# Norms of a transformer stack on one Trainium2 core: centred tokens multiplied unscaled, the reciprocal deviation applied afterwards

## The chip, the cores and the metric

The kernel runs on one core of a Trainium2 chip. Its engines are TensorE (PE), VectorE (DVE), ScalarE (ACT) and GpSimd (POOL); SyncE (SP) issues the transfers from memory. They run side by side and wait for each other on semaphores that the kernel writes by hand. The metric is the device time of one execution in microseconds (us), the median of several runs; less is better.

## What is computed

The kernel is a stack of six blocks on 8 sequences of 64 tokens with 512 features. Each block adds to x a function of the layer norm of x (no learned scale or shift):

```python
x = x + _L0_xattn_ref(_layernorm(x, axis=-1), ctx_512, ...)   # stage A
x = x + _L0_attn_ref(_layernorm(x, axis=-1), ...)             # stage B
x = x + _L0_ffn_ref(_layernorm(x, axis=-1), ...)              # stage C
x = x + _L1_xattn_ref(_layernorm(x, axis=-1), ctx_512, ...)   # stage D
x = x + _L1_attn_ref(_layernorm(x, axis=-1), ...)             # stage E
x = x + _L1_ffn_ref(_layernorm(x, axis=-1), ...)              # stage F
```

The change touches B and D. In B (self attention, 16 heads of 32) queries, keys and values are products of the normed tokens; queries and keys are turned by position (`x * cos + x_rot * sin`) before the scores. In D (cross attention, 16 heads) only the queries come from the tokens:

```python
q_hk = (hidden_q @ Wq.T).reshape(Bv, Sv, H, K)
q_big = jnp.einsum('bshk,hkq->bshq', q_hk, w_kc_q)
q_big = _apply_rope(q_big, sin_q[None, :, None, :], cos_q[None, :, None, :])
q_r = jnp.einsum('bshq,hqr->bhsr', q_big, W_qr)
scores = jnp.einsum('bhsr,bhlr->bhsl', q_r, k_r)
```

All of these are linear in the token, so a factor per token (the reciprocal deviation of the norm) may be applied at any later point before the softmax, and to the values before they are mixed.

## The kernel before

The 512 tokens lie in the free dimension, the 512 features as four tiles f of 128 partitions: `x`, `xc` (centred), `sq` (squares) are 128 x 4 x 512 in f32. A product with both operands kept to f32 precision is made of three fp32r products (lines 958 to 960): every operand is split into a high part (a cast to fp32r) and a low part (the rest, made by the helper `low`, line 2331). `xn` holds both parts of the normed tokens; `wpair` those of the weights.

Weights come as one stream of chunks. SP loads chunk n into one of two `landing` slots when chunk n - 2 has been split (`load`, line 609); POOL splits it into `wpair` (lines 673 and 676) when PE is done with chunk n - 2; PE waits for the split (`chunk_ready`). All of SP's transfers go out on one queue in the order of the code.

The norm before (`layer_norm`, one function on each engine): PE multiplies a sum of the feature tiles by a matrix of 1/512 (lines 996 to 1003), so the mean of each token stands on all partitions. DVE subtracts it (line 2339) in four steps of two tiles by half of the tokens. ACT squares the first half of the tokens (line 1845), DVE the second (line 2346). Meanwhile PE runs filler products (`keep_going`, line 980), then sums the squares over the features (line 1020). ACT makes the reciprocal deviation by a logarithm and an exponential (lines 1851 and 1854) into `rstd`, DVE multiplies `xc` by it (line 2354), ACT casts the high part (line 1859), DVE subtracts for the low part, and PE starts with the projections in the order in which these parts come (`normal_tiles`, lines 1055 to 1060), in five groups (`NORMAL_GROUPS`).

In stage B the first chunk gives the first query and key tile, the next two chunks the values of all heads in four groups of 128 tokens each (line 1213 and on); between the two the first queries and keys are turned (`rope_products`, line 1220). Only when ACT has copied all values (line 1886) do the first scores run (line 1102).

In stage D the first two chunks give the states of heads 0 and 1 (the second of them for half of the tokens after the first is whole), and then head by head: three query tiles (`head_queries`), which DVE turns by position (lines 2746 to 2770), the rotary products of the head before (line 1469), the states of the head after the next (`head_states`), and the latent queries of the head before (line 1482), which ACT copies into `big` (line 2020). Before the stage the last output tiles of C are added to x in halves (`add_half_pair`, line 2408). SP waits for all of these additions, then issues four large transfers for stage D (rotary weights of 2 and of 12 heads, the key tables `rope_k`, the context `kv` of batch 0; lines 616 to 628), and only then the weight chunks of head 1. With the last heads POOL splits the first queries and keys and rotates the context of batch 1 (`context_steps`, lines 702 to 725); PE transposes the rotated context into keys (line 1431) from the first unit on. A loop over the other batches follows.

## Time and profile before

| | |
|---|---|
| median of 3 runs | 1333.03 us (1332.7 to 1337.58) |
| profiled execution, its own time (span) | 1330.8 us |
| PE busy | 1305.3 us, 98% |
| DVE, ACT, POOL busy | 907.9, 634.2, 654.1 us |
| chain that ended last | PE 90%, DVE 5%, ACT 3% |

The span runs from the first to the last instruction; a run's time holds some 2 us more. Busy times of PE are modelled to the end of each product, so successive products overlap in the table; what counts is when they start. A releaser named behind an idle time is what ended it.

### The profile page before, as it was taken

How to read it: one execution, taken by the hardware profiler on the slowest of the kernel's cores; microseconds unless marked ns; L12 is line 12 of the kernel's file. 1: busy time of each engine (PE TensorE's matmuls, PEld its weight loads, DVE VectorE, ACT ScalarE, POOL GpSimd, SP SyncE). 2: the span in 40 equal slices, each digit the busy share in tenths (PEclk: the TensorE clock that was granted, in tenths of full speed). 3: DMA queues.
4: the chain of work that ended last, by engine and by line, in shares of the span. 5: the costliest groups of instructions: out<-in, count | busy, mean ns of one | idle time of the engine just before them, and what ended most of it. 6: DMA issues, size and time to landing. Idle time of an engine off the chain costs nothing.

```text
span 1330.8 us, 22030 instructions
## 1 busy us (share of the span) xinstructions
PE 1305.3 (98%) x8543; PEld 1076.1 (81%) x8549; DVE 907.9 (68%) x1429; ACT 634.2 (48%) x1310; POOL 654.1 (49%) x480
## 2 busy tenths in 40 slices
PE   8999999999999998999999999999999999999999
PEld 5677778778876665999999999999778888767887
DVE  6556766659768886877778777777456777563222
ACT  4524443253343345666666666666234456632111
POOL 3342577768847657043153153200555656635664
PEclk9999999999999999999999999999999999999999
DMA  4111233322343220000000001000231122212222
GB/s 171 50 64 50 64 87 95 87 80 88 95 157 106 62 62 27 27 1 26 24 4 27 1 27 39 21 1 11 72 108 64 65 80 67 93 40 88 95 95 79
DMA packets 31618, 83.16 MB, mean 62 GB/s; under 512 B 3488, under 2 KB 5664, under 8 KB 31264
## 3 DMA queue, kind: packets, MB, share of 16 engines
q1 hardware_dynamic: 31520, 81.81, 19.1%
q8 instruction: 67, 1.10, 0.3%
q14 instruction: 31, 0.25, 0.1%
HBM read 80.75 MB, written 1.05 MB: 61 GB/s over the span
## 4 chain that ended last, share of the span: by engine, by line
PE 90%; DVE 5%; ACT 3%; issue 1%; POOL 0%; DMA 0%; SPq 0%; POOLq 0%; DVEq 0%
PE psum L958 25%; PE psum L959 23%; PE psum L960 23%; PE psum L1538 7%; PE psum L1482 1%; PE psum L1469 1%; PE psum L1055 1%; PE psum L1431 1%; PE psum L1020 1%; PE psum L1056 1%; PE psum L1060 1%; DVE xc L2339 1%; PE psum L1738 1%; PE psum L1712 1%; PE psum L1725 1%
## 5 line engine op out<-in xcount | busy, mean ns | idle before, releaser
L673 POOL TENSOR_SCALAR wpair<-landing 128x1024 fp32r<-128x1024 f32 (+4 forms) x114 | 97.3, 854 | 357.2 <-PE psum L960 214.2
L958 PE MATMUL psum<-xn,wpair 128*128 128x512 f32 x548 | 222.3, 406 | 0.4 <-POOL wpair L676 0.4
L676 POOL TENSOR_TENSOR wpair<-landing,wpair 128x1024 fp32r<-128x1024 f32 (+4 forms) x114 | 213.9, 1876 | 9.5
L959 PE MATMUL psum<-xn,wpair 128*128 128x512 f32 x548 | 216.1, 394 | 0.0
L960 PE MATMUL psum<-xn,wpair 128*128 128x512 f32 x548 | 215.9, 394 | 0.0
L2331 DVE TENSOR_TENSOR expo_t<-psum,expo_t 128x512 fp32r<-128x512 f32 (+1 forms) x224 | 144.4, 651 | 74.3 <-ACT expo_t L2100 70.6
L2100 ACT CAST expo_t<-psum 128x512 fp32r<-128x512 f32 (+1 forms) x224 | 124.1, 564 | 115.5 <-PE psum L1538 115.5
L958 PE MATMUL psum<-expo_t,kv_pair 128*128 128x256 f32 (+1 forms) x416 | 133.6, 321 | 0.2 <-DVE expo_t L2331 0.2
L1538 PE MATMUL psum<-const,expo 128*128 128x128 f32 (+1 forms) x832 | 127.6, 273 | 0.9 <-DVE expo_t L2331 0.6
L958 PEld LDWEIGHTS psum<-xn,wpair 128*128 128x128 f32 x548 | 103.3, 188 | 30.6 <-issue 6.7
L796 POOL TENSOR_TENSOR wpair<-landing,wpair 128x512 fp32r<-128x512 f32 x80 | 122.2, 1528 | 6.7
L960 PEld LDWEIGHTS psum<-xn,wpair 128*128 128x128 f32 x548 | 103.2, 188 | 25.7
L2810 DVE TENSOR_REDUCE part_max<-psum 128x1 f32<-128x804 f32 x126 | 120.3, 986 | 3.8 <-PE psum L960 1.8
L959 PEld LDWEIGHTS psum<-xn,wpair 128*128 128x128 f32 x548 | 103.4, 189 | 22.3
L959 PE MATMUL psum<-expo_t,kv_pair 128*128 128x256 f32 (+1 forms) x416 | 116.8, 281 | 0.0
L960 PE MATMUL psum<-expo_t,kv_pair 128*128 128x256 f32 (+1 forms) x416 | 116.8, 281 | 0.0
L958 PE MATMUL psum<-kv_t,q_pair 128*128 128x402 f32 x256 | 98.4, 384 | 3.2 <-ACT expo L2093 1.8
L702 POOL TENSOR_TENSOR kv_turn<-kv,rope_k 128x832 f32<-128x832 f32 x7 | 13.8, 1977 | 178.1 <-DMA kv<-in_ctx 178.1
L1538 PEld LDWEIGHTS psum<-const,expo 128*128 128x128 f32 (+1 forms) x832 | 96.0, 140 | 2.3 <-DVE expo_t L2331 1.1
L793 POOL TENSOR_SCALAR wpair<-landing 128x512 fp32r<-128x512 f32 x80 | 58.5, 731 | 68.2 <-issue 67.8
L959 PE MATMUL psum<-kv_t,q_pair 128*128 128x402 f32 x256 | 88.7, 346 | 0.0
L960 PE MATMUL psum<-kv_t,q_pair 128*128 128x402 f32 x256 | 88.2, 344 | 0.0
(347 smaller groups left out, 3017.9 us busy)
## 6 DMA issues: line engine op xcount, KB each, us to landing
landing<-in_weights SPq DMA_DIRECT2D x60, 512.0 KB, 3.3
landing<-in_weights SPq DMA_DIRECT2D x103, 256.0 KB, 2.6
kv<-in_ctx SPq DMA_DIRECT2D x8, 832.0 KB, 4.4
landing<-in_weights SPq DMA_DIRECT2D x15, 320.0 KB, 2.9
landing<-in_weights SPq DMA_DIRECT2D x16, 192.0 KB, 2.3
rotary_w<-in_rotary SPq DMA_DIRECT2D x1, 1920.0 KB, 7.4
rope_k<-in_rope_k SPq DMA_DIRECT2D x1, 1664.0 KB, 10.9
const<-in_constants SPq DMA_DIRECT2D x1, 1184.0 KB, 8.8
```

What stands on the lines that cost most here:

```text
L673: pool.tensor_scalar(wpair[:, slot, 0, 0:width], landing[:, slot, 0:width], 1.0, 1.0, ALU.mult, ALU.mult).then_inc(chunk_high, 1)
L676: pool.tensor_tensor(wpair[:, slot, 1, 0:width], landing[:, slot, 0:width], wpair[:, slot, 0, 0:width].bitcast(F32), ALU.subtract).then_in ...
L702: pool.tensor_tensor(kv_turn[:, :, 0:half], kv[:, :, half:CD], sin[:, :, 0:half], ALU.mult)
L793: pool.tensor_scalar(quarter_part(q, 0), quarter(landing, q), 1.0, 1.0, ALU.mult, ALU.mult).then_inc(chunk_high, 1)
L796: pool.tensor_tensor(quarter_part(q, 1), quarter(landing, q), quarter_part(q, 0).bitcast(F32), ALU.subtract).then_inc(chunk_split, 1)
L958: pe.matmul(out, w(0), act(0), start=start, stop=False)
L959: pe.matmul(out, w(0), act(1), start=False, stop=False)
L960: return pe.matmul(out, w(1), act(0), start=False, stop=stop)
L1538: mm = pe.transpose(bank(k_bank)[0:rows, at:at + P], expo[:, k % 2, r, t * P:t * P + rows], constant("ident"))
L2100: act.copy(expo_t[0:rows, q % 4, 0, 0:width], bank(k_bank)[0:rows, 0:width]).then_inc(exp_t_high, 1)
L2331: return dve.tensor_tensor(out, value, high.bitcast(F32), ALU.subtract)
L2810: dve.tensor_reduce(part_max[:, r, half:half + 1], psum[:, first:first + 2, 0:402], mybir.AxisListType.XY, ALU.max).then_inc(max_part, 1)
```

## The change

For the norms of stages B and D (k = 1 and 3, `RAW`) the centred tokens are cast and split directly, in four groups (`RAW_GROUPS`), and multiplied unscaled. The squares (all on ACT now) are taken behind the casts; DVE adds the four tiles of squares into one, so that PE needs one f32 product (`raw_variance`) in place of sixteen of half the width. ACT makes the reciprocal deviation from it (`raw_deviation`). In stage B it is multiplied into the tables of sine and cosine (`scaled_tables`), and four transposes on PE (`turn_scale`) bring it to one value per token and partition, by which ACT scales the values while it copies them. In stage D it goes to `query_scale`, and POOL multiplies the latent queries in `big` by it, a batch at a time (`scale_queries`). The rope products of stage B move into the second half of the values. The later tile of stage D goes to bank 5. Filler products in these two norms are four instead of six. Some semaphores are merged.

```diff
+            def scale_queries(b, first, end, latents=None):
+
+                if latents is not None:
+                    pool.wait_ge(q_lat_in, latents)
+                heads = big[:, bass.ds(XH * S * b + first * S, (end - first) * S)].rearrange("p (h s) -> p h s", s=S)
+                scale = query_scale[:, bass.ds(S * b, S)].unsqueeze(1).broadcast_to([P, end - first, S])
+                pool.tensor_tensor(heads, heads, scale, ALU.mult).then_inc(queries_scaled, 1)
...
+                        if head == 12:
+                            pool.wait_ge(raw_scale, SCALE_BEFORE[3] + 2)
+                            scale_queries(0, 0, 8, 8 + 1)
...
+                scale_queries(0, 8, XH, XH + 1)
+                scale_queries(1, 0, XH)
                 pool.wait_ge(keys_low, 4)
                 whole(context_steps(1, 1, False))
...
+                        scale_queries(2 * i + j, 0, XH)
                         whole(context_steps(2 * i + j, j, True))
...
-        LN_BANKS = ((6, 4, 5), (1, 2, 7), (6, 7, 2)) + ((0, 1, 2),) * 3
+        LN_BANKS = ((6, 4, 5), (2, 7, 7), (6, 7, 2), (1, 3, 2)) + ((0, 1, 2),) * 2
+        RAW = (1, 3)
+        RAW_GROUPS = ((0, 0, 2), (0, 2, 4), (1, 0, 2), (1, 2, 4))
+        SCALED_AT = {1: rstd, 3: query_scale}
...
+            def raw_norm(k):
+
+                summed_means(k)
+                keep_going(LN_BANKS[k][1], 4)
+
+            def raw_variance(k, k_bank):
+
+                pe.wait_ge(raw_sums, SUMS_BEFORE[k] + 3)
+                pe.matmul(bank(k_bank), mean_w[:, :], sq[:, 0, :], start=True, stop=True).then_inc(raw_products, 1)
...
+                def turn_scale():
+
+                    pe.wait_ge(raw_scale, SCALE_BEFORE[1] + 2)
+                    for g in range(G):
+                        mm = pe.transpose(bank(7)[:, g * P:(g + 1) * P], rstd[:, g * P:(g + 1) * P], constant("ident"))
+                    mm.then_inc(raw_products, 1)
+
                 for c in range(2):
                     chunk_ready(BB + 1 + c)
-                    if c:
-                        rope_products(0)
                     for g in range(G):
                         mm = all_values((BB + 1 + c) % 2, g, lambda part, k: xn[:, part, k, :], 2, 2 * c, c == 1, 3)
                         if c == 1 and g < G - 1:
                             mm.then_inc(v_done, 1)
-                    mm.then_inc(chunk_used, 1)
+                        if c == 0 and g == G - 1:
+                            mm.then_inc(chunk_used, 1)
+                            turn_scale()
+                        if c == 0 and g == 0:
+                            raw_variance(1, 7)
+                        if c == 1 and g == 1:
+                            rope_products(0)
+                mm.then_inc(chunk_used, 1)
...
-                             [(bank(6), slot_tile((DB + 1) % 2, 0), chunk_used)])
+                             [(bank(5), slot_tile((DB + 1) % 2, 0), chunk_used)])
...
+                    if h == 1:
+                        raw_variance(3, 7)
...
+            def raw_norm(k):
+
+                def high(group):
+                    half, first, end = RAW_GROUPS[group]
+                    act.wait_ge(ln_centred, 4 * k + group + 1)
+                    act.copy(xn[:, 0, first:end, HALVES[half]], xc[:, first:end, HALVES[half]]).then_inc(ln_high, 1)
+
+                def squares(group):
+                    half, first, end = RAW_GROUPS[group]
+                    act.activation(sq[:, first:end, HALVES[half]], xc[:, first:end, HALVES[half]], ACT.Square
+                                   ).then_inc(raw_squared, 1)
+
+                act.preload_act_table_set("natural_log_exp_and_others")
+                high(0)
+                high(1)
+                squares(0)
+                high(2)
+                squares(1)
+                high(3)
+                squares(2)
+                squares(3)
+
+            def raw_deviation(k, k_bank):
+
+                to = SCALED_AT[k]
+                act.wait_ge(raw_products, PRODUCTS_BEFORE[k] + 1)
+                act.activation(to[:, :], bank(k_bank), ACT.Ln, bias=eps[:, 0:1]).then_inc(raw_scale, 1)
+                act.wait_ge(raw_scale, SCALE_BEFORE[k] + 1)
+                act.activation(to[:, :], to[:, :], ACT.Exp, scale=-0.5).then_inc(raw_scale, 1)
...
-                    act.copy(v_tok[:, g, :], bank(3 * stage + g)).then_inc(v_in, 1)
+                    if stage:
+                        act.activation(v_tok[:, g, :], bank(3 + g), ACT.Copy, scale=value_scale[:, g:g + 1]
+                                       ).then_inc(v_in, 1)
+                    else:
+                        act.copy(v_tok[:, g, :], bank(g)).then_inc(v_in, 1)
...
-                layer_norm(1)
+                raw_norm(1)
+                raw_deviation(1, 7)
+                act.wait_ge(raw_products, PRODUCTS_BEFORE[1] + 2)
+                act.copy(value_scale[:, :], bank(7).rearrange("p (g t) -> p g t", g=G)[:, :, 0]).then_inc(raw_scale, 1)
+                act.wait_ge(raw_scale, SCALE_BEFORE[1] + 3)
...
+                    act.wait_ge(queries_scaled, (1 if k < 2 else 2) if 8 * i + k < 4 else 2 * i + k // 4 + 2)
...
-                act.preload_act_table_set("exp_and_others")
...
+                    if h == 1:
+                        raw_deviation(3, 7)
                     if h:
                         rotary_queries_in(h - 1)
                     if h < XH - 2:
                         states_high(h + 2)
                     if h:
                         latent_queries_in(h - 1)
+                    if h == 2:
+                        act.preload_act_table_set("exp_and_others")
                     if h == XH - 3:
-                        act.wait_ge(q_lat_in, 8 + 1)
...
+            def raw_norm(k):
+
+                def centre(group):
+                    half, first, end = RAW_GROUPS[group]
+                    cols = HALVES[half]
+                    mean = bank(LN_BANKS[k][2 * half if k == 3 else 0])[:, cols].unsqueeze(1).broadcast_to([P, 2, T // 2])
+                    dve.tensor_tensor(xc[:, first:end, cols], x[:, first:end, cols], mean, ALU.subtract
+                                      ).then_inc(ln_centred, 1)
+
+                def raw_low(group):
+                    half, first, end = RAW_GROUPS[group]
+                    dve.wait_ge(ln_high, rounded_before(k) + group + 1)
+                    low(xn[:, 1, first:end, HALVES[half]], xc[:, first:end, HALVES[half]],
+                        xn[:, 0, first:end, HALVES[half]]).then_inc(ln_low, 1)
+
+                if k == 3:
+                    add_half_pair(1, 0)
+                    dve.wait_ge(ln_mean, MEANS_DONE[k] - 1)
+                    dve.wait_ge(x_ready, 4 * k - 1)
+                else:
+                    dve.wait_ge(ln_mean, MEANS_DONE[k])
+                    dve.wait_ge(x_ready, 4 * k)
+                centre(0)
+                centre(1)
+                if k == 3:
+                    raw_low(0)
+                    add_half_pair(1, 1)
+                    dve.wait_ge(ln_mean, MEANS_DONE[k])
+                    dve.wait_ge(x_ready, 4 * k)
+                    centre(2)
+                else:
+                    centre(2)
+                    raw_low(0)
+                raw_low(1)
+                centre(3)
+                raw_low(2)
+                raw_low(3)
+
+            def raw_squares(k, half):
+
+                dve.wait_ge(raw_squared, 4 * raws(k) + 2 * half + 2)
+                cols = HALVES[half]
+                dve.tensor_tensor(sq[:, 0:2, cols], sq[:, 0:2, cols], sq[:, 2:4, cols], ALU.add).then_inc(raw_sums, 1)
+
+            def raw_square_sum(k):
+
+                dve.wait_ge(raw_sums, SUMS_BEFORE[k] + 2)
+                dve.tensor_tensor(sq[:, 0, :], sq[:, 0, :], sq[:, 1, :], ALU.add).then_inc(raw_sums, 1)
...
+            scaled_cos, scaled_sin = sq[:, 2, :], sq[:, 3, :]
+
+            def scaled_tables():
+
+                dve.wait_ge(raw_scale, SCALE_BEFORE[1] + 2)
+                for n, (to, table) in enumerate(((scaled_cos, "cos_b"), (scaled_sin, "sin_b"))):
+                    dve.tensor_tensor(by_batch(to), by_batch(rstd[:, :]), over_batches(constant(table)), ALU.mult
+                                      ).then_inc(raw_sums, 1)
+                dve.wait_ge(raw_sums, SUMS_BEFORE[1] + 5)
+
             def rope_parts(f):
 
                 for side, (out, raw) in enumerate(((q_t[:, :], q_raw), (k_t[:, 0, :], k_raw))):
                     dve.wait_ge(chunk_used, b_chunk(f) + 1) if side else dve.wait_ge(q_done, f + 1)
                     if f:
                         dve.wait_ge(scores, FT + f)
-                    for to, table in ((out, "cos_b"), (raw[:, :], "sin_b")):
-                        dve.tensor_tensor(by_batch(to), by_batch(bank(side)), over_batches(constant(table)),
-                                          ALU.mult).then_inc(rope_steps, 1)
+                    for to, table in ((out, scaled_cos), (raw[:, :], scaled_sin)):
+                        dve.tensor_tensor(to, bank(side), table, ALU.mult).then_inc(rope_steps, 1)
...
-                layer_norm(1)
+                raw_norm(1)
+                raw_squares(1, 0)
+                raw_squares(1, 1)
+                raw_square_sum(1)
+                scaled_tables()
...
                 states_low(0)
+                raw_squares(3, 0)
                 states_low(1)
+                raw_squares(3, 1)
+                raw_square_sum(3)
```

Where the instructions stand now, at three places. First, DVE at the norm of stage D, from the first addition of the last half pair (`x<-x,psum`) on. Before:

```order
L2408 TENSOR_TENSOR x<-x,psum 128x2x256
L2339 TENSOR_TENSOR xc<-x,psum 128x2x256 [waits x_ready,ln_mean]
L2339 TENSOR_TENSOR xc<-x,psum 128x2x256
L2408 TENSOR_TENSOR x<-x,psum 128x2x256
L2339 TENSOR_TENSOR xc<-x,psum 128x2x256 [waits x_ready,ln_mean]
L2339 TENSOR_TENSOR xc<-x,psum 128x2x256
L2346 TENSOR_TENSOR sq<-xc 128x2x256 [waits ln_centred]
```

The same place on DVE after; `xn<-xc,xn` is a low part, which waits for ACT's cast:

```order
L2555 TENSOR_TENSOR x<-x,psum 128x2x256
L2490 TENSOR_TENSOR xc<-x,psum 128x2x256 [waits x_ready,ln_mean]
L2490 TENSOR_TENSOR xc<-x,psum 128x2x256
L2437 TENSOR_TENSOR xn<-xc,xn 128x2x256 [waits ln_high]
L2555 TENSOR_TENSOR x<-x,psum 128x2x256
L2490 TENSOR_TENSOR xc<-x,psum 128x2x256 [waits x_ready,ln_mean]
L2437 TENSOR_TENSOR xn<-xc,xn 128x2x256 [waits ln_high]
L2490 TENSOR_TENSOR xc<-x,psum 128x2x256
L2437 TENSOR_TENSOR xn<-xc,xn 128x2x256 [waits ln_high] x2
```

A low part with its wait now stands between the centring of the first half and the second addition to x, for which SP waits.

Second, PE in head 1 of stage D, from the last of its three query tiles on (`turned,rotary_w` are the rotary products of head 0). Before:

```order
L958 MATMUL psum<-hk_pair,wpair 128x512 [waits q_rotated]
L959 MATMUL psum<-hk_pair,wpair 128x512
L960 MATMUL psum<-hk_pair,wpair 128x512
L1469 MATMUL psum<-turned,rotary_w 64x512 [waits q_rotated,rotary_loaded_0]
L1469 MATMUL psum<-turned,rotary_w 64x512
```

The same place on PE after:

```order
L999 MATMUL psum<-hk_pair,wpair 128x512 [waits q_rotated]
L1000 MATMUL psum<-hk_pair,wpair 128x512
L1001 MATMUL psum<-hk_pair,wpair 128x512
L1092 MATMUL psum<-sq,mean_w 128x512 [waits raw_sums]
L1532 MATMUL psum<-turned,rotary_w 64x512 [waits q_rotated,rotary_loaded_0]
L1532 MATMUL psum<-turned,rotary_w 64x512
```

The variance product stands between the query tiles and the rotary products.

Third, POOL behind the last head of stage D (`kv_t` are the low parts of the first keys, `kv_turn<-kv,rope_k` opens the rotation of batch 1). Before:

```order
L734 TENSOR_TENSOR kv_t<-kv_turn,kv_t 128x449 [waits keys_high]
L737 TENSOR_TENSOR kv_t<-kv_turn,kv_t 128x1
L702 TENSOR_TENSOR kv_turn<-kv,rope_k 128x13x64 [waits ctx_loaded,keys_low]
L703 TENSOR_TENSOR kv_turn<-kv,rope_k 128x13x64
L707 TENSOR_TENSOR kv<-kv,rope_k 128x1664 [waits kv_step]
L711 TENSOR_TENSOR kv<-kv,kv_turn 128x1024 [waits kv_step]
```

The same place on POOL after:

```order
L741 TENSOR_TENSOR kv_t<-kv_turn,kv_t 128x449 [waits keys_high]
L744 TENSOR_TENSOR kv_t<-kv_turn,kv_t 128x1
L785 TENSOR_TENSOR big<-big,small 128x512 [waits q_lat_in]
L785 TENSOR_TENSOR big<-big,small 128x1024
L709 TENSOR_TENSOR kv_turn<-kv,rope_k 128x13x64 [waits ctx_loaded,keys_low]
L710 TENSOR_TENSOR kv_turn<-kv,rope_k 128x13x64
```

Two scalings now stand ahead of the rotation, and the first of them waits for the latent queries of the last head.

## Rows read from the trace of the kernel before

**Rows 1.** The page's first part: busy us (share of span) xinstructions of each engine.

```profile
PE 1305.3 (98%) x8543; PEld 1076.1 (81%) x8549; DVE 907.9 (68%) x1429; ACT 634.2 (48%) x1310; POOL 654.1 (49%) x480
```

**Rows 2.** Timeline of PE, stage B's norm: start, us, line, xcount [idle before <-releaser].

```profile
61.95 1.88 PE L1003 MATMUL psum<-x,mean_w 128*128 128x512 f32 x4
63.88 1.24 PE L980 MATMUL psum<-zero_b 128*128 128x512 bf16 x5
...
69.27 0.44 PE L1055 MATMUL psum<-xn,wpair 128*128 128x256 f32 x1
...
75.53 0.39 PE L958 MATMUL psum<-wpair,xn 128*128 128x512 f32 x1
75.76 0.39 PE L959 MATMUL psum<-wpair,xn 128*128 128x512 f32 x1
```

**Rows 3.** Timelines of DVE and ACT, the same stretch.

```profile
63.87 2.48 DVE L2339 TENSOR_TENSOR xc<-x,psum 128x512 f32<-128x512 f32 x4 [0.69 <-PE psum L1003]
66.39 1.75 DVE L2346 TENSOR_TENSOR sq<-xc 128x512 f32<-128x512 f32 x2
...
64.59 1.23 ACT L1845 ACTIVATE sq<-xc 128x512 f32<-128x512 f32 x2 [5.92 <-DVE xc L2339]
```

**Rows 4.** Timeline of PE, stage D's norm and heads 0 and 1.

```profile
392.17 0.47 PE L1055 MATMUL psum<-xn,wpair 128*128 128x256 f32 x1
...
399.20 0.49 PE L958 MATMUL psum<-hk_pair,wpair 128*128 128x512 f32 x1 [0.41 <-POOL wpair L676]
...
404.57 0.50 PE L958 MATMUL psum<-hk_pair,wpair 128*128 128x512 f32 x1 [0.20 <-POOL wpair L676]
...
406.57 0.50 PE L958 MATMUL psum<-hk_pair,wpair 128*128 128x512 f32 x1 [0.34 <-DVE turned L2770]
```

**Rows 5.** Timelines of DVE and ACT, stage D's norm.

```profile
386.47 1.28 DVE L2339 TENSOR_TENSOR xc<-x,psum 128x512 f32<-128x512 f32 x2
387.68 0.68 DVE L2408 TENSOR_TENSOR x<-x,psum 128x512 f32<-128x512 f32 x1
...
387.20 1.23 ACT L1845 ACTIVATE sq<-xc 128x512 f32<-128x512 f32 x2 [7.69 <-DVE xc L2339]
```

**Rows 6.** DMA issues, 380 to 430 us (KB, us to landing); POOL's timeline there.

```profile
rotary_w<-in_rotary SPq DMA_DIRECT2D x1, 1920.0 KB, 7.4
rope_k<-in_rope_k SPq DMA_DIRECT2D x1, 1664.0 KB, 10.9
...
kv<-in_ctx SPq DMA_DIRECT2D x1, 832.0 KB, 12.5
...
402.91 0.51 POOL L673 TENSOR_SCALAR wpair<-landing 128x384 fp32r<-128x384 f32 x1 [1.80 <-DMA landing<-in_weights]
```

**Rows 7.** Stretches: busy of PE, PEld, DVE, ACT, POOL; clock, DMA, GB/s. PE's timeline.

```profile
1005.00:1006.00 1.00, 1.00 (x7) 1.00 (x7) 0.18 (x2) 0.00 (x0) 0.81 (x1) 0.66 0.00 0
...
1008.00:1009.00 1.00, 1.00 (x5) 0.76 (x4) 0.94 (x2) 0.99 (x2) 0.00 (x0) 0.63 0.52 209
...
1328.00:1330.00 2.00, 0.00 (x0) 0.00 (x0) 0.25 (x1) 0.00 (x0) 0.00 (x0) 0.90 0.55 208
...
1006.61 0.63 PE L960 MATMUL psum<-xn,wpair 128*128 128x512 f32 x1
1007.04 0.63 PE L958 MATMUL psum<-xn,wpair 128*128 128x512 f32 x1
```

**Rows 8.** Timelines of POOL, ACT and PE, from stage D's last head to the first unit.

```profile
516.08 1.95 POOL L702 TENSOR_TENSOR kv_turn<-kv,rope_k 128x832 f32<-128x832 f32 x1 [0.98 <-DMA kv<-in_ctx]
...
523.87 2.34 POOL L711 TENSOR_TENSOR kv<-kv,kv_turn 128x1024 f32<-128x1024 f32 x1
...
520.75 0.59 ACT L2020 COPY big<-psum 128x512 f32<-128x512 f32 x1 [0.63 <-PE psum L1482]
...
533.57 0.60 PE L1431 MATMUL psum<-const,kv 128*128 128x128 f32 x4
```

**Rows 9.** Timeline of POOL, the rotation of batch 2.

```profile
564.25 1.98 POOL L702 TENSOR_TENSOR kv_turn<-kv,rope_k 128x832 f32<-128x832 f32 x1 [30.89 <-DMA kv<-in_ctx]
```

More of the change, by code:

```diff
@@ L874, in perceiver_stack, with raws, plains, rounded_before @@
         MEANS_DONE = (1, 2, 3, 5, 6, 7)
-        LN_BANKS = ((6, 4, 5), (1, 2, 7), (6, 7, 2)) + ((0, 1, 2),) * 3
+        LN_BANKS = ((6, 4, 5), (2, 7, 7), (6, 7, 2), (1, 3, 2)) + ((0, 1, 2),) * 2
+        RAW = (1, 3)
+        RAW_GROUPS = ((0, 0, 2), (0, 2, 4), (1, 0, 2), (1, 2, 4))
+        SCALED_AT = {1: rstd, 3: query_scale}
+        def raws(k):
+            return sum(1 for j in range(k) if j in RAW)
+        def plains(k):
+            return k - raws(k)
+        def rounded_before(k):
+            return 5 * plains(k) + 4 * raws(k)
+        def groups_of(k):
+            return RAW_GROUPS if k in RAW else NORMAL_GROUPS
         def b_chunk(f):
@@ L1015, in square_sums @@
                 if half and k:
-                    pe.wait_ge(ln_squared_late, 2 * (k - 1) + pair + 1)
+                    pe.wait_ge(ln_squared_late, 2 * (plains(k) - 1) + pair + 1)
                 else:
-                    pe.wait_ge(ln_squared, 2 * k + 2 * min(k, 1) + 2 * half + pair + 1)
+                    pe.wait_ge(ln_squared, 2 * plains(k) + 2 * min(k, 1) + 2 * half + pair + 1)
                 for f in (2 * pair, 2 * pair + 1):
@@ L1047, in normal_tiles @@
             def normal_tiles(k, tiles, later=()):
-                for group, (half, first_f, end_f) in enumerate(NORMAL_GROUPS):
+                for group, (half, first_f, end_f) in enumerate(groups_of(k)):
                     now = tiles if half else [*tiles, *later]
-                    pe.wait_ge(ln_high, 5 * k + group + 1)
+                    pe.wait_ge(ln_high, rounded_before(k) + group + 1)
                     for out, weights_of, _ in now:
@@ L1410, in _ @@
             if runs("D"):
-                layer_norm(3)
+                raw_norm(3)
                 def head_states(h):
@@ L2024, in states_high @@
                     act.wait_ge(chunk_used, (DB + h if h < 2 else DB + 2 * h - 1) + 1)
-                    act.copy(hk_pair[:, h % 2, 0, :], bank(6 if h == 1 else 0)).then_inc(hk_high, 1)
+                    act.copy(hk_pair[:, h % 2, 0, :], bank(5 if h == 1 else 0)).then_inc(hk_high, 1)
                 def moved_halves(h):
@@ L2335, in centre @@
                 def centre(half):
-                    k_bank = LN_BANKS[k][2 * half if k == 3 else 0]
-                    mean = bank(k_bank)[:, HALVES[half]].unsqueeze(1).broadcast_to([P, 2, T // 2])
+                    mean = bank(LN_BANKS[k][0])[:, HALVES[half]].unsqueeze(1).broadcast_to([P, 2, T // 2])
                     for pair in range(2):
@@ L2351, in normalise @@
                     cols = HALVES[half]
-                    dve.wait_ge(ln_rstd, 2 * k + half + 1)
+                    dve.wait_ge(ln_rstd, 2 * plains(k) + half + 1)
                     tiles = xc[:, first:end, cols]
@@ L2733, in states_low @@
                     dve.wait_ge(hk_high, h + 1)
-                    low(hk_pair[:, h % 2, 1, :], bank(6 if h == 1 else 0), hk_pair[:, h % 2, 0, :]).then_inc(hk_low, 1)
+                    low(hk_pair[:, h % 2, 1, :], bank(5 if h == 1 else 0), hk_pair[:, h % 2, 0, :]).then_inc(hk_low, 1)
                 def two_tiles(ap):
```

66 lines of the change are left out of this document (32 added, 34 removed).

## The prediction

> **What bounds the kernel now.** I read the page's first line, then the timelines of the two norms that the change touches, then the queues that feed the stages behind them. TensorE (PE) is busy for 1305.3 of 1330.8 us [rows 1]; no other engine comes near. So only two things can shorten the run: fewer products on PE, or shorter waits of PE, and both are to be looked for inside the two norms.
>
> In the self attention's norm the last mean products (four records, two f32 products) start at 61.95 and last 1.88 us. Filler products follow from 63.88, then the square sums, and the first real product (line 1055) starts at 69.27; the value products start at 75.53 [rows 2]. So 5.4 us lie between the means and the first projection, and the 48 projection products take 6.26 us. The reader is to see who works meanwhile: VectorE (DVE) centres four tiles from 63.87 in 2.48 us, 0.62 us each, ScalarE (ACT) squares the first two from 64.59 in 1.23 us, also 0.62 us each [rows 3]. The input of a cast is thus ready where ACT starts its first square. In the cross attention's norm the first projection starts at 392.17, the first head's query products at 399.20, the second head's at 404.57 after a short wait for POOL, with a stall of 0.34 us for DVE at 406.57 [rows 4].
>
> **The change part by part.** All is counted against the profiled execution, whose own time is its span of 1330.8 us; the median of the runs shown, 1333.03 us, is 2.2 us above, and I carry that over.
>
> *Self attention, start.* Now ACT casts the centred pair as soon as it is centred. It did its first square at 64.59 [rows 3]; a cast in that place ends near 65.2, and PE starts at about 65.25 instead of 69.27: -4.0 us. The block of 48 products then runs at the pace of DVE, which must also make the low parts: four centrings and four subtractions, about 0.62 us each. POOL is splitting weights there, and a DVE operation on SBUF alone is slowed by it: the two squares at 66.39 took 1.75 us instead of 1.23 [rows 3]. The first two low parts meet that. I let the block take 6.5 us instead of 6.26: +0.2.
>
> *Self attention, what is put back.* One f32 product for the variance, a 512-column one as the means, 0.9 us by half of 1.88 [rows 2]. [...] The logarithm, the exponential and two scaled tables (four operations of 0.6 to 0.7 us) have five groups of value products as cover and cost nothing; if that cover were gone it would be 2.6 us. [...] Moving the rope products by two value groups costs nothing: DVE is done with the rotated parts by then. Sum: -4.0 + 0.2 + 0.9 + 0.5 = -2.4 us, from -3.1 (no slowing, transposes nearly free) to -1.6.
>
> *Cross attention, start.* By the same count DVE centres at 386.47, ACT starts at 387.20 [rows 5], and PE can start at 387.9 instead of 392.17: 4.3 us earlier. POOL and PE carry that through the first head: its queries start at 394.9 instead of 399.20, and the 5.2 us of products up to 404.57 end at 400.1.
>
> *Cross attention, where it goes.* The second head's query weights are the next thing. POOL split them at 402.91, released by the DMA, not by PE [rows 6]. Ahead of that transfer on SP's queue stand four large ones (rotary weights in two parts, key tables, context), issued when the last half pair is added to x. They land strictly in the order of issue: the second rotary part 7.4, the tables 10.9, the context 12.5 us after issue [rows 6]; the context is the smallest of the three and lands last, although the four go out back to back on one queue. So the head's weights land when the pile is through, however early they are asked for. And the pile starts later: the new order puts a low part, which waits for ACT's cast, ahead of the addition of the second half pair. The addition ran at 387.68, directly after the second centring; now it waits for the cast (387.20 + 0.62) and the subtraction, and runs at 388.5: +0.8 us. PE starts the second head at 405.4 instead of 404.57, after an idle time of 5.3 us. The 4.3 us are gone, and 0.8 more.
>
> [...]
>
> In that second head stands the new variance product, whose inputs were ready long before: +0.9 us on the path. The 0.34 us stall for DVE goes, as DVE has had 5 us to catch up; nothing else is late there: -0.3. Together +0.8 + 0.9 - 0.3 = +1.4 us.
>
> *The clock.* At the kernel's end PE has no product from 1328 to 1330, and the granted clock over that stretch is 0.90: it fell to 0.50 for the last 0.4 us of it [rows 7]. An idle time of 5.3 us is more than twice as long. [...] I expect one such stretch at 405: +1.6 us, from 0 (the clock holds) to 2.1.
>
> [...]
>
> *Queries scaled on POOL.* The first scaling, behind the twelfth head's splits, takes half of the 2.34 us that a 1024-element operation took at 523.87 [rows 8]; POOL has pauses there and PE is a head ahead. The two behind the first keys are different. They wait for the last head's latent queries, which ACT copied at 520.75 + 0.59, and the rotation of batch 1's context, which started at 516.08 on its DMA, is queued behind them. Its first keys were complete at 523.87 + 2.34 = 526.2, and PE turned them at 533.57 [rows 8], a reserve of 7.4 us. Now: 521.4 + 1.2 + 2.3 = 524.9, plus the same 10.1 us, 535.1. PE waits 1.6 us: from 0.8 (a scaling at half the price) to 3.4 (half as dear again). The six scalings in the loop stand in POOL's wait for the next context, 30.89 us in the first case [rows 9]; 2.3 us in it cost nothing.
>
> *The rest* (semaphores merged, the fourth norm's bank numbers, the exponential's table loaded two heads later into a pause of ACT) has no work on PE's path: nothing.
>
> Sum: -2.4 + 1.4 + 1.6 + 1.6 = +2.2 us; 1330.8 + 2.2 = 1333.0 in the profile, 1335.2 as a median. A measurement of this kernel can tell 0.5%, 6.7 us, from no change, so this is no difference.
>
> **The rivals.**
> 1. *The pile of transfers is not in the way* (the small transfer overtakes it, or less of it is left). Then the cross attention keeps its 4.3 us, pays 0.9 for the variance and has no idle time and no low clock: -2.4 - 4.3 + 0.9 + 1.6 = -4.2, 1328.9 us. Against it: the order of landing [rows 6]. For it: POOL was ready for these weights 1.80 us before they came, and that wait alone does not tell queueing from a slow trip.
> 2. *The reserve of batch 1's keys suffices*, because the scaling is cheaper than the 1024-element addition or PE comes later to them by the low clock's knock-on. Then +0.6, 1333.6 us. For it: the margin is 1.6 of 9 us. Against: both ends move with the last head.
> [...]
> 4. *The early start is not had*: the casts or low parts come late, so that both norms begin as before. Then the self attention pays 1.4, the cross attention 0.9, the scaling 1.6, with no idle time to drop the clock: +3.9, 1336.9 us. Against: the old squares stand exactly where the casts go [rows 3, 5].
>
> **How the numbers follow.** Forecast 0.66; rival 1 0.12; rival 2 0.12; rival 3 0.05; rival 4 0.05. The forecast with its bounds goes from 1331.5 (cheap transposes, no low clock) to 1338. Rival 2 lies within; to leave no more than 2 in 10 outside, the range goes down part of the way to rival 1: 1329.5 to 1338. Faster by over 0.5% needs less than 1326.4, rival 1 together with rival 2 or more: 0.06. Slower by over 0.5%, above 1339.7, is rival 3 and a little of what I overlook: 0.06. The rest, 0.88, is no difference.
>
> **What would show it.** In the new trace: the self attention's first projection 1.4 us after the means instead of 5.4, and its first scores about 2.4 us earlier; the cross attention's first projection over 4 us earlier against its means; PE idle for some 5 us before the second head's queries, with POOL's split released by the DMA; a granted clock of 0.50 in the microseconds behind; the addition of the last half pair 0.8 us later against the first centring; POOL's rotation of batch 1 behind two new operations, and PE waiting about 1.6 us for its first keys. I am wrong if the weights of the second head land before the context, or if PE never waits for those keys.

## The result, and the profile after

| | median of the runs | profiled span | against before, 95% interval |
|---|---|---|---|
| before (six runs, the three above among them) | 1332.43 us | 1330.8 us | |
| changed | 1338.49 us (1337.05 to 1340.28) | 1335.0 us | 1.0037 [1.0024, 1.0051] |

The change costs 0.37%: 4.9 us by the ratio, 6.1 by the medians of the table. The forecast was +2.2 us, 1335.2; the ratio times the median shown before, 1333.03, is 1338.0, the upper end of the range. By the bound of 0.5% it is no difference, but the interval lies above 1: the kernel is a little slower.

The page's first part, of the kernel after:

```profile
span 1335.0 us, 21995 instructions
...
PE 1293.1 (97%) x8521; PEld 1071.4 (80%) x8521; DVE 920.1 (69%) x1421; ACT 635.6 (48%) x1309; POOL 673.8 (50%) x489
```

PE is busy 12 us less than in [rows 1], yet the run is longer: PE waits more. The timeline of PE after, in the two norms, answers to [rows 2, 4] (start, us, line, operands, idle before and what ended it):

```profile
64.84 0.36 PE L1106 MATMUL psum<-xn,wpair 128*128 128x256 f32 x1 [0.66 <-ACT xn L1948]
...
67.12 0.73 PE L1111 MATMUL psum<-xn,wpair 128*128 128x256 f32 x4 [1.09 <-DVE xn L2437]
...
382.48 1.13 PE L1037 MATMUL psum<-sq,mean_w 128*128 128x256 f32 x4 [0.51 <-DVE sq L2549]
...
384.94 0.36 PE L1106 MATMUL psum<-xn,wpair 128*128 128x256 f32 x1 [0.47 <-ACT xn L1948]
...
397.43 0.39 PE L1001 MATMUL psum<-xn,wpair 128*128 128x512 f32 x1
404.34 0.79 PE L999 MATMUL psum<-hk_pair,wpair 128*128 128x512 f32 x1 [6.52 <-POOL wpair L683]
404.93 0.63 PE L1000 MATMUL psum<-hk_pair,wpair 128*128 128x512 f32 x1
405.36 0.63 PE L1001 MATMUL psum<-hk_pair,wpair 128*128 128x512 f32 x1
```

Both norms let PE start early, and in stage D the gain ends in front of the second head: 6.52 us of nothing, and then products 0.43 us apart. POOL's row there (answering to [rows 6]) names the transfer:

```profile
402.70 0.51 POOL L680 TENSOR_SCALAR wpair<-landing 128x384 fp32r<-128x384 f32 x1 [7.98 <-DMA landing<-in_weights]
```

That is what was forecast. What was not forecast is in the loop over the batches. The waits of PE from 540 to 930 us (engine, line, releaser: us in total, times, longest), first of the kernel before, then of the kernel after:

```profile
PE psum L1538 <- DVE expo_t L2331: 0.6, 1, 0.6
PE psum L1553 <- DVE big L2891: 0.3, 1, 0.3
```

```profile
PE psum L1603 <- DVE kv_t L2437: 6.5, 5, 1.3
PE psum L1603 <- DVE expo_t L2437: 0.6, 1, 0.6
```

Five new waits of 1.3 us, one for each batch. DVE and POOL at the first of them, timelines of the kernel after:

```profile
588.07 2.62 DVE L2437 TENSOR_TENSOR q_pair<-big,q_pair 128x256 fp32r<-128x256 f32 x1
590.61 0.68 DVE L2437 TENSOR_TENSOR kv_t<-psum,kv_t 128x512 fp32r<-128x512 f32 x1
...
588.01 2.40 POOL L785 TENSOR_TENSOR big<-big,small  x1
```

DVE's low part of the next queries, 0.41 us in most units, takes 2.62 us while POOL's scaling runs, from 588.01 to 590.41. The keys' low part is queued behind it, and PE waits for that. One more thing differs, from the first stage on: successive 512-column products start closer together, 0.2305 us instead of 0.2332, although no line there has changed (in the runs below).

### The profile page after: what moved, and what is told of

Read it like the earlier page. It is cut to its first block, busy times and chain, and to the rows that moved or that the text cites. A ratio compares the mean times of both kernels' runs of the same rounds, so it can differ in the third digit from the quotient of the medians.

```text
span 1335.0 us, 21995 instructions
## 1 busy us (share of the span) xinstructions
PE 1293.1 (97%) x8521; PEld 1071.4 (80%) x8521; DVE 920.1 (69%) x1421; ACT 635.6 (48%) x1309; POOL 673.8 (50%) x489
## 4 chain that ended last, share of the span: by engine, by line
PE 84%; DVE 8%; ACT 4%; issue 1%; DMA 1%; POOL 0%; SPq 0%; POOLq 0%; DVEq 0%
PE psum L999 23%; PE psum L1000 22%; PE psum L1001 22%; PE psum L1603 6%; PE psum L1545 1%; DVE part_max L2973 1%; PE psum L1532 1%; DVE q_pair L2437 1%; PE psum L1111 1%; ACT expo_t L2206 1%; PE psum L1106 1%; DVE expo_t L2437 1%; PE psum L1107 1%; DMA landing<-in_weights 1%; ACT expo L2199 1%
```

## The experiments

All are compared with the kernel before by runs on the same chip.

**The kernel before once more**, for a profile on the chip of the next three runs.

> The kernel before once more, on the chip of the following runs. Theory 1 (the change itself made the plain products of the later stages closer together): its successive 512-column products start 0.233 us apart as in the profile of before, and the granted clock falls to 0.50 near 1005 us as there. Theory 2 (that differs from chip to chip and from run to run): products 0.229 to 0.230 us apart in the feed-forward stages, as in the profile of the changed kernel, span near 1328 us, and the clock falls at 1005 or not.

Measured: 1333.31 us, span 1331.5. Timeline of PE in stage C, nine successive products, of the kernel before (again) and of the changed kernel:

```profile
379.83 0.40 PE L958 MATMUL psum<-mid_pairs,wpair 128*128 128x512 f32 x1
...
381.70 0.40 PE L960 MATMUL psum<-mid_pairs,wpair 128*128 128x512 f32 x1
```

```profile
379.73 0.39 PE L999 MATMUL psum<-mid_pairs,wpair 128*128 128x512 f32 x1
...
381.56 0.40 PE L1001 MATMUL psum<-mid_pairs,wpair 128*128 128x512 f32 x1
```

Eight steps take 1.87 us there and 1.83 here. Over some 550 steps between 200 and 340 us the mean is 0.2332 in both profiles of before and 0.2305 in that of the changed kernel and in the next three runs, which share this chip. So the chip is not the cause; the program is. The fall of the clock near 1005 us is there again too, and the profile of the changed kernel does not have it.

**The loop's scalings behind DVE's queries.**

```diff
+                        pool.wait_ge(qu_low, 4 * (2 * i + j) - 5)
                         scale_queries(2 * i + j, 0, XH)
```

> The changed kernel, with each scaling of the loop held back until VectorE has made the low part of the second-next unit's queries. Theory 1 (VectorE's subtraction on SBUF is held while POOL's scaling runs, and PE waits 1.3 us for what is queued behind it, five times): the subtraction takes 0.4 us again instead of 2.62, the five waits of PE go, the time falls by 6.0 to 6.5 us, to about 1332. Theory 2 (PE waits in the first unit of a batch for the scaled queries themselves or for the context that POOL reaches later): the five waits stay or move, the time is unchanged within 1 us or longer.

Measured: 1331.49 us, ratio 0.9982 [0.9972, 0.9992], against 1.0037 of the changed kernel: 7.0 us less by the medians; by the spans of the two profiles 4.1, as this one has three falls of the clock and the changed kernel's one. The waits of PE from 540 to 930 us, and the same place on DVE and POOL:

```profile
PE psum L1604 <- DVE expo_t L2438: 0.6, 1, 0.6
PE psum L1619 <- DVE big L3055: 0.3, 1, 0.3
```

```profile
591.00 0.42 DVE L2438 TENSOR_TENSOR q_pair<-big,q_pair 128x256 fp32r<-128x256 f32 x1
...
591.99 2.42 POOL L785 TENSOR_TENSOR big<-big,small  x1 [1.02 <-DVE q_pair L2438]
```

The scaling is as long as ever, one microsecond later; the five waits are gone. Theory 1 holds: it was the overlap, not the work.

**The rotation of batch 1 ahead of the scalings.**

```diff
-                scale_queries(0, 8, XH, XH + 1)
-                scale_queries(1, 0, XH)
                 pool.wait_ge(keys_low, 4)
-                whole(context_steps(1, 1, False))
+                steps = context_steps(1, 1, False)
+                for _ in range(3):
+                    next(steps)
+                scale_queries(0, 8, XH, XH + 1)
+                whole(steps)
+                pool.wait_ge(qu_low, 3)
+                scale_queries(1, 0, XH)
```

> The changed kernel, with the rotation of batch 1's context back in front of the two scalings behind the last head; the second of them waits for the low part of unit 2's queries. Theory 1 (as predicted: the rotated keys of batch 1 come late, and PE waits for POOL): the wait of 1.54 us before the first turned keys goes, -1.5 to -2 us. Theory 2 (PE waits for VectorE's low part of the turned exponentials, as the trace names it): the wait stays at 1 to 1.5 us and the time is unchanged.

Measured: 1338.12 us, ratio 1.0038 [1.0026, 1.0051]: no change in time that can be measured. In the changed kernel the turned keys have this row on PE's timeline, and in this run the key wait is gone and another, which before has too (0.28 us), is back:

```profile
536.13 0.63 PE L1494 MATMUL psum<-const,kv 128*128 128x128 f32 x4 [1.54 <-DVE expo_t L2437]
```

```profile
538.11 0.43 PE L1607 MATMUL psum<-const,expo 128*65 128x128 f32 x2 [0.29 <-DVE kv_t L2441]
```

The wait was for POOL, though the trace names DVE: with POOL's part moved it went. But theory 1's 1.5 to 2 us did not come: the first unit's end (538.88 in the changed kernel) is only 0.8 us earlier (1.1 counted from 527 us, where this run was 0.37 behind). The loop keeps its five waits of 1.3 us.

**The key tables and the context behind the next heads' weights.**

```diff
                     load_rotary(1, 2, ROTARY_HEADS)
-                    sp.dma_start(rope_k[:, :, :, :], ...)
-                    sp.dma_start(kv[:, :, :], ctx_in[0])...
                     for head in range(1, 6):
                         run_region(sp, ...)
+                        if head == 1:
+                            sp.dma_start(rope_k[:, :, :, :], ...)
+                        if head == 2:
+                            sp.dma_start(kv[:, :, :], ctx_in[0])...
```

> The changed kernel, with the key tables issued behind the weights of the second head and the context of batch 0 behind those of the third, instead of both ahead of the second head's. Theory 1 (as predicted: the second head's weights only wait in SP's queue behind the large transfers): PE's idle time of 6.52 us before the second head shrinks to under 1 us, the granted clock stays at 1.00 there, the time falls by 6 to 8 us. Theory 2 (the weights are late for another reason, such as the slot they land in or the trip itself): the idle time stays above 4 us, the time falls by less than 2 us.

Measured: 1336.27 us, ratio 1.0028 [1.0014, 1.0042]. The second head starts at 399.38 without the idle time, and the clock stays at 1.00 there, so the weights did only wait in the queue. But the gain is 1 to 2 us by the medians, not 6 to 8: its third query tile now waits. PE's and DVE's timelines of this run:

```profile
399.38 0.40 PE L1001 MATMUL psum<-hk_pair,wpair 128*128 128x512 f32 x1
...
403.65 0.50 PE L1001 MATMUL psum<-hk_pair,wpair 128*128 128x512 f32 x1 [2.71 <-DVE turned L2932]
...
393.02 1.07 DVE L2528 TENSOR_TENSOR sq<-sq 128x512 f32<-128x512 f32 x1
...
395.33 1.65 DVE L2533 TENSOR_TENSOR sq<-sq 128x512 f32<-128x512 f32 x1
396.91 1.21 DVE L2908 TENSOR_TENSOR xc<-psum,const 128x1024 f32<-128x1024 f32 x1
...
400.50 1.76 DVE L2924 TENSOR_TENSOR xc<-xc,const 128x512 f32<-128x512 f32 x1
```

The additions of squares stand ahead of the first head's rotation, and two of the three are longer beside POOL's splits: 1.07 and 1.65 us, against 0.64 and 0.69 in the self attention's norm of the changed kernel (69.56 to 71.57 us), where POOL is idle. The prediction had them "caught up" during the idle time; with that gone they are the next bound. Nor is this profile a typical run: it is the fastest of its seven (1333.78 us, mean clock 0.999, one fall of the clock in the self attention's norm); the others took 1334.28 to 1339.18 us at 0.994 to 0.997. So falls of the clock that this trace does not show may take a part of the missing gain.

**The three edits together.**

> The changed kernel with the three edits of the runs before together: scalings of the loop behind VectorE's queries, the rotation of batch 1 ahead of the scalings, key tables and context behind the weights of the next heads. Theory 1 (the three losses are separate places): the gains add, 6.5 + 1 + 2 to 3 us below the changed kernel, about 1328 to 1329 us, some 0.3% below the kernel before. Theory 2 (one edit uses up another's cover): 1331 us or more.

Measured: 1325.91 us, ratio 0.9944 [0.9931, 0.9958]: below both bounds, 12.6 us under the changed kernel by the medians. DVE's wait in the second head was 0.89 us this time, its 1.76-us operation back at 0.68. The gains of the three runs before, by their medians, add up to 9.6 us only. The runs here had a mean clock of 0.997 to 0.999, those of the changed kernel 0.994 to 0.997; how much of the rest is the clock was not tried.

**The self attention's part alone** (stage D and its scalings as in the kernel before).

```diff
-        RAW = (1, 3)
+        RAW = (1,)
...
-                raw_norm(3)
+                layer_norm(3)
```

> Only the self attention's norm with unscaled tokens; the cross attention as in the kernel before. By the prediction's terms alone the time is 2.4 us below the kernel before. Theory 1 (on top of that every dense product of every kernel with the new tile in its memory plan starts 0.2305 instead of 0.2332 us after the one ahead, wherever the norm stands): 6 to 7 us below before, about 1326.5, and no wait in the loop over batches. Theory 2 (the closer products come with the cross attention's part): products 0.2332 us apart, 1330.7.

Measured: 1330.25 us, ratio 0.9971 [0.9959, 0.9983], products 0.2305 us apart. So the closer products do not come with stage D; but theory 1's time is missed by 3.8 us, and the shift of the tiles alone gives 1328.15 (the next run but one). Here the clock fell inside the new norm. Stretches of the profile (busy of PE, PEld, DVE, ACT, POOL; clock, DMA, GB/s) of this run, then of the changed kernel:

```profile
66.00:68.00 2.00, 0.89 (x4) 0.79 (x4) 2.00 (x3) 0.95 (x2) 0.61 (x1) 0.79 0.25 35
68.00:70.00 2.00, 2.00 (x12) 2.00 (x11) 1.92 (x4) 1.60 (x3) 0.00 (x0) 0.50 0.60 229
```

```profile
66.00:68.00 2.00, 0.91 (x8) 0.88 (x8) 2.00 (x3) 0.87 (x2) 0.52 (x1) 1.00 0.19 68
68.00:70.00 2.00, 2.00 (x19) 2.00 (x19) 1.92 (x4) 1.68 (x3) 0.00 (x0) 1.00 0.49 195
```

12 rows of products in two microseconds instead of 19. The value product that starts at 73.83 in the changed kernel starts at 75.38 here: of the 1.8 us that the norm gives there, about 1.5 are gone. The second head of stage D then waits 2.00 us for its weights, with one more fall of the clock behind. In these runs the part alone does not pay: it is 2.1 us above the bare shift.

**The squares' additions behind heads 1 to 3, with the three edits.** The variance product and the deviation go to head 5 with them (not in the lines below).

```diff
                 states_low(0)
-                raw_squares(3, 0)
                 states_low(1)
-                raw_squares(3, 1)
-                raw_square_sum(3)
+                dve.wait_ge(raw_squared, 8)
...
+                    if 1 <= h < 3:
+                        raw_squares(3, h - 1)
+                    if h == 3:
+                        raw_square_sum(3)
```

> The fourth run's three edits, and VectorE's three additions of squares of the cross attention no longer ahead of the first head's rotation but one each behind heads 1, 2 and 3, with the variance product and the deviation in head 5. Theory 1 (with the large transfers out of the way these additions are what the second head's third query tile waits for, 2.71 us in the third run): that wait falls to under 1 us, 2 us less than the run with the three edits alone. Theory 2 (VectorE is slowed there by POOL's splits, whatever it does first): the wait stays above 2 us and the time is the same within 0.5 us.

Measured: 1323.7 us, ratio 0.9921 [0.9907, 0.9934], the fastest of all, 10.0 us under before (1333.72 in these runs). DVE's wait in the second head is 0.22 us. Against the run with three edits it is 2.2 us by the medians, but the intervals meet and the profiled spans stand the other way (1324.7 and 1323.1; this profile has two falls of the clock, that one has one): the wait went, its price is not settled.

**One unused tile in the kernel before.**

```diff
+        value_scale = sb("value_scale", [P, G])
         big = sb("big", [P, B * XH * S])
```

> The kernel before with one line more: an unused tile of 4 columns, declared where the changed kernel declares the one for the value scale, so that all tiles behind it lie at the changed kernel's addresses. Theory 1 (the closer products come from where the operands lie in memory): successive 512-column products start 0.2305 us apart instead of 0.2332, and the time falls by 4 to 6 us, to about 1328. Theory 2 (they come from the merged semaphores or another part of the program): 0.2332 us, time unchanged.

Measured: 1328.15 us, ratio 0.9956 [0.9942, 0.9969]; mean step 0.2305 us between 200 and 340 us. The timeline of PE in stage C:

```profile
379.68 0.39 PE L960 MATMUL psum<-mid_pairs,wpair 128*128 128x512 f32 x1
...
381.51 0.39 PE L959 MATMUL psum<-mid_pairs,wpair 128*128 128x512 f32 x1
```

Eight steps in 1.83 us. A line that computes nothing moves the time by 5.6 us, more than the whole change was forecast to (2.2). `wpair` is declared ahead of the new tile and did not move. Taken apart by the operand beside it, from 200 to 340 us, the step falls from 0.2333 us in the kernel before to 0.2294 with `mid_pairs`, to 0.2296 with `hid_pair`, and only to 0.2323 with `xn`.

**The same tile four times as wide, in the changed kernel.**

```diff
-        value_scale = sb("value_scale", [P, G])
+        value_scale = sb("value_scale", [P, 4 * G])[:, 0:G]
```

> The changed kernel with the new tile four times as wide (16 columns, 64 bytes a partition, of which the first 4 are used). The tiles behind it then start at 32 above a multiple of 64 bytes, as in the kernel before; in the changed kernel they start at multiples of 64. Theory 1 (the closer products come from starts at multiples of 64 bytes): the 512-column products start 0.2332 us apart again and the time rises by 5 to 6 us, to about 1344: that is the price of the change without the shift. Theory 2 (any move of the tiles away from where they were does it): 0.2305 us, time as the changed kernel.

Measured: 1343.5 us, ratio 1.0084 [1.0070, 1.0098]; mean step 0.2338 us. With 64 bytes a partition in place of 16 the closer products are gone. That they come from starts at multiples of 64 bytes was the author's estimate; the runs, with three positions in all, do not show it. So the change without the closer products costs about 10 us (1333.38 to 1343.5), and they give some 4 of them back (against 1339.47 us, the changed kernel beside these runs).

**Fillers in PE's idle time**, and **the changed kernel again** beside them.

```diff
                 for h in range(XH):
+                    if h == 1:
+                        keep_going(7, 20)
                     head_queries(h)
```

> The changed kernel with 20 filler products ahead of the second head's queries in the cross attention, where PE has nothing to do for 6.5 us. Theory 1 (as predicted: the granted clock falls because PE stands idle there, and the fall costs more than the idle time itself): the clock stays at 1.00 from 400 to 408 us, the second head's products start 0.23 us apart instead of 0.43, and 1.0 to 1.6 us are gained. Theory 2 (the clock falls there whatever PE does, or the fillers hold up the second head): 0.50 as before, or the gain is under 0.5 us.

> The changed kernel once more, beside the two runs above on the same chip. Theory 1 (its loss against before is steady): 4 to 6 us above the kernel before, with a low clock and an idle time of 5 to 6.5 us ahead of the second head. Theory 2 (a part of the loss is chance of one profile): the idle time under 3 us or the loss under 3 us.

Measured: 1336.53 us, ratio 1.0026 [1.0016, 1.0036], with fillers; 1339.47 us, 1.0045 [1.0032, 1.0059], without. Stretches of the run without, then with:

```profile
405.00:406.00 1.00, 1.00 (x4) 0.81 (x3) 0.00 (x0) 0.00 (x0) 1.00 (x1) 0.50 0.65 178
```

```profile
405.00:406.00 1.00, 1.00 (x5) 0.82 (x6) 0.00 (x0) 0.00 (x0) 0.92 (x2) 1.00 0.15 12
```

The clock stays up: theory 1 holds, and 2.9 us are gained by the medians. In the traces, from 404 to 408 us, the run with fillers gains 1.6 us on the other; the rest of the medians' difference has no place in them (its second head starts 0.70 us later and its ninth product 0.90 us earlier); elsewhere the two profiles differ in falls of the clock, near 530 us without the fillers, near 69 and 1015 us with them. The idle time and the low clock of the changed kernel came again (6.07 us, 0.50).

## Why the prediction held where it did, and where it failed

The kernel before with the unused tile has the changed kernel's addresses, so the changed kernel is held against that one, point by point. PE's timeline, first of the one with the tile, then of the changed kernel (its rows at 382.48, 384.94 and 404.34 stand above); lines 1539 and 1603 are the first and the last unit of the loop:

```profile
85.22 0.39 PE L960 MATMUL psum<-wpair,xn 128*128 128x512 f32 x1
...
383.56 1.13 PE L997 MATMUL psum<-sq,mean_w 128*128 128x256 f32 x4 [0.51 <-DVE sq L2403]
...
390.24 0.47 PE L1056 MATMUL psum<-xn,wpair 128*128 128x256 f32 x1
...
403.49 0.51 PE L959 MATMUL psum<-hk_pair,wpair 128*128 128x512 f32 x1 [1.07 <-POOL wpair L677]
...
406.26 0.65 PE L1470 MATMUL psum<-turned,rotary_w 128*64 128x512 f32 x2
...
535.27 0.43 PE L1539 MATMUL psum<-const,expo 128*65 128x128 f32 x2 [0.28 <-DVE kv_t L2332]
...
928.21 0.38 PE L1539 MATMUL psum<-const,expo 128*65 128x128 f32 x2
```

```profile
83.57 0.39 PE L1000 MATMUL psum<-wpair,xn 128*128 128x512 f32 x1
...
408.78 0.65 PE L1532 MATMUL psum<-turned,rotary_w 128*64 128x512 f32 x2
...
538.88 0.39 PE L1603 MATMUL psum<-const,expo 128*65 128x128 f32 x2
...
938.50 0.38 PE L1603 MATMUL psum<-const,expo 128*65 128x128 f32 x2
```

The third row of the table is contained in the fourth. The rows from stage B to the clock, without the third, add up to the 8.6 us between the spans 1326.4 and 1335.0; the last row is what the unused tile alone did to the kernel before.

| step | forecast, us | shown, us |
|---|---|---|
| stage B, start to values | -2.4 | -1.8 (85.22 to 83.57 is -1.65, and the changed kernel's last mean products, at 61.44, were 0.18 behind) |
| stage C | 0 | +0.6, not traced further |
| stage D, first projection after the means | -4.3 | -4.2 (6.68 to 2.46) |
| second head after the means | +0.8 | +1.9 (19.93 to 21.86) |
| to the rotary products: variance, stall, clock | +0.9 - 0.3 + 1.6 | +1.7 (2.77 to 4.44) |
| first keys of batch 1 | +1.6 | +1.1 (+2.52 to +3.61 at the first unit) |
| loop over the batches | 0 | +6.7 (+3.61 to +10.29 at the last unit) |
| behind the loop: no fall of the clock near 1005 | 0 | -1.7 (10.29 to the spans' 8.6, not taken apart further) |
| addresses | 0 | -5.1 (spans 1331.5 to 1326.4) |

**Stage B** gave less than put, within its bounds. The start is right; the block of 48 products lasts from 64.84 to 71.97, 7.1 us instead of the 6.5 put: the first two low parts take 2.51 us, with POOL's split of the weights beside them from 64.14 to 66.52, and the next two, with POOL idle, 1.45. The slowing was named, its size was too small. The variance product costs what was put, 0.9 us (73.14 to 74.46, less two steps of 0.23). No run of the kernel before shows the 0.5 us that the sum puts for the transposes; in the changed kernel they took 0.45 (78.17 to 79.08, likewise). Rival 4 (no early start) falls.

**Stage D** went as the prediction had it, through the queue of large transfers: the last addition to x ran 1.98 us after the first centring (383.45 to 385.43) instead of 1.21 [rows 5], which is the 0.8 put, and the second head waited for its weights. Rival 1 falls: the weights of the second head came last, and when the queue was rearranged the idle time vanished. Mis-sized is the pile: the idle time is 6.5 us in this profile instead of 5.3. SP's two issues of the rotary weights took 1.84 us, against 0.80 in the profile before, and the second part landed 9.4 us after its issue, not 7.4 [rows 6]. In five profiles with these norms and the unaltered queue the idle time was 4.8 to 6.5 us, and in each SP was over a microsecond on an issue that takes 0.4 in the profile before; why was not tried. The clock fell to 0.50 as put, and the fillers, with which it was 1.00 from 405 to 406 us, show that the idle time was the cause at this place. No run of the kernel before shows the 1.6 us that the sum puts for it; in its place the runs showed, from the second head's first product to its ninth, 1.3 us in the changed kernel's profile (3.26 against 1.97 with fillers) and 1.6 in the repeat.

**Batch 1's keys**: the mechanism was right, its size 1.1 instead of 1.6, within the bounds; by the medians it could not be seen at all. Rival 2 falls: PE did wait.

**The step that failed** is "The six scalings in the loop stand in POOL's wait for the next context, 30.89 us in the first case [rows 9]; 2.3 us in it cost nothing." I looked at POOL's own idle time [rows 9] and not at what runs beside it. The trace of before had the sign: DVE's low part of the queries, at 574.01, takes 0.73 us while POOL's addition runs, and up to 1.18 in later batches, against 0.41 elsewhere:

```profile
574.01 0.73 DVE L2331 TENSOR_TENSOR q_pair<-big,q_pair 128x256 fp32r<-128x256 f32 x1
```

The price is what is queued behind: five times 1.3 us, in each of the batches where POOL comes to the scaling as DVE comes to the queries. The size is nearly that of the two operations one after the other: 0.41 plus 2.40 us, less the 0.06 us of POOL's head start, is 2.75, and 2.62 was measured. Why the overlap holds DVE, no run shows. That DVE is slower beside POOL (1.75 us instead of 1.23 [rows 3]) was also the prediction's own argument in stage B; it was not asked again for the loop.

**What made the total come out near** is luck: a second omission of the other sign, the addresses, -5.1 us against the loop's +6.7. The time lies at the upper end of the range only because these two errors nearly cancel, and the sum alone would not have told; with the wide tile, and so without the closer products, the changed kernel takes 1343.5 us, outside it. Rival 3, the clock staying low, did not come; the forecast of no difference over 0.5% holds for the total.

## What to carry to other kernels

An engine's idle time alone does not say that new work in it is hidden: here POOL had 30.89 us to spare [rows 9], and its 2.40 us of scaling made a subtraction of VectorE 2.62 us long instead of 0.41. Ask of each operation moved to GpSimd which operation of VectorE it will meet, and what is queued behind that one. An early start is worth what the next arrival lets it be (here 4.2 us at the first projection, nothing at the second head): look at the queue in front of the next weights first, as the idle time can bring the clock down too (here to 0.50, behind 6.52 us). And hold a change against a kernel with the same addresses: a new tile of 16 bytes a partition moved this kernel by 5.6 us, more than the change was forecast to (2.2).

## What the runs showed of the hardware

One tile more ahead of `big` changed PE's pace. With a tile of 16 bytes a partition there (changed kernel, and before with one unused tile) successive 512-column products start 0.2305 us apart between 200 and 340 us; without it (both profiles of before) 0.2332, and with one of 64 bytes (the changed kernel with the wide tile) 0.2338. In the kernel before, the 16 bytes are worth 5.6 us of 1333 by the medians, 5.1 by the spans. Of the two operands of these products only the one beside `wpair` moved; whether its own start does it, or something else that moved with it, was not separated.

The granted clock falls to 0.50 at places that move between executions of much the same program: inside the self attention's new norm in four of the ten profiles that have it, between 522 and 538 us in five of these ten, and near 1005 us in all three profiles with both old norms, in neither of the changed kernel's two, but in three of the other eight (at 1000 to 1017 us). Those priced here cost 1.3 to 1.7 us each, and runs of one program differ by a few of them: the changed kernel's six go from 1337.05 us at a mean clock of 0.997 to 1340.28 at 0.994.
